# State-space layers with the residual in PSUM and smaller pieces; an expert layer with 24 places computed ahead

### Which function is being tuned?

```python
h = jnp.swapaxes(x, -1, -2)
for i in range(NLAYERS):                      # 4 layers
    z = layer_norm(h) * ln_scale[i] + ln_bias[i]
    y = irfft(rfft(u, n) * rfft(K, n), n)[..., :Lq] + D[:, None] * u   # K from 64 modes of each feature
    y = gelu(y)
    z = jnp.einsum('oh,bhl->bol', Wout, y) + bout[None, :, None]
    z1, z2 = jnp.split(z, 2, axis=1)
    h = z1 * sigmoid(z2) + h
...
topk_vals, topk_idx = jax.lax.top_k(x_flat @ Wg + bg + bias, 2)        # 8 experts, 64 -> 128 -> 64
combine = (one_hot(topk_idx, 8) * softmax(topk_vals)[..., None]).sum(axis=1)
h = relu(einsum('td,edh->teh', x_flat, W1) + b1)
y = einsum('teh,ehd->ted', h, W2) + b2
out = einsum('ted,te->td', y, combine)
```

### Which lines change?

The residual stays in banks 4 to 7 of PSUM through all four layers, and the matmul that turns and centres `gl` accumulates on it; ScalarE squares it from there and VectorE scales it from there into `uu`. The other matmuls of a layer share banks 0 to 3, with waits for the reads of those banks. Normalisation is done in quarters of the features, the products of the states in halves, each of which releases its matmuls; the order of quarters is 0, 2, 1, 3, and two of the four copies into `yy` go from VectorE to ScalarE. In the last stage the first-layer results have 24 places: 24 steps are computed before the loop, and the loop computes 16 steps ahead. GpSimd clears the memory and sets the ones of `x65`, released by the last layer's output matmuls; the weight loads have the same release.

```diff
+        def turned_tiles(t, u):
+
+            jp, c2 = u // 2, u % 2
+            return t[:, 16 * jp:16 * jp + 16].rearrange("p (jj g c) d -> p g jj c d", jj=2, c=2)[:, :, :, c2, :]
...
-        h8 = cut(16384, 8, 512)
+
+        HID, HID_AHEAD = 24, 16
+        h_low, h_high = cut(4096, 8, 512), cut(16384, 16, 512)
+
+        def hid(n):
+            i = n % HID
+            return h_high[:, i] if i < 16 else h_low[:, i - 16]
...
-            sp.wait_ge(s["us_out"], 1)
+            sp.wait_ge(s["y_ps"], 4 * NL)
...
-            pool.wait_ge(s["us_out"], 1)
+            pool.wait_ge(s["y_ps"], 4 * NL)
             pool.memset(wg32, 0.0).then_inc(s["zk_ready"], 1)
             pool.memset(b2d, 0.0).then_inc(s["zk_ready"], 1)
+            pool.memset(cut(14336, 512), 0.0).then_inc(s["cleared"], 1)
+            pool.memset(cut(12288, 2048), 0.0).then_inc(s["cleared"], 1)
+            pool.wait_ge(s["cleared"], 2)
+            pool.memset(w1e[64:128], 0.0).then_inc(s["cleared"], 1)
+            pool.memset(x65[64:128].rearrange("p t q -> p (t q)"), 1.0).then_inc(s["cleared"], 1)
...
             def squares(l, u):
-                act.wait_ge(s["cen_ready"], 12 + l * 4 + u + 1)
-                A(squares4[:, 8 * u:8 * u + 8], unit(us, u), ACT.Square).then_inc(s["sq_out"], 1)
+                act.wait_ge(s["gt_ps"], l * 4 + u + 1)
+                A(squares4[:, 8 * u:8 * u + 8].rearrange("p t d -> p (t d)"), ps[:, 4 + u, :], ACT.Square)\
+                    .then_inc(s["sq_out"], 1)
...
-                for k in range(4):
-                    act.wait_ge(s["y_ps"], l * 4 + k + 1)
-                    A(yg[:, 4 * k:4 * k + 4, :], ps[:, 4 + k, :].rearrange("p (g t) -> p g t", g=4),
+                for n, k in enumerate(Y_ORDER):
+                    act.wait_ge(s["y_ps"], l * 4 + n + 1)
+                    A(yg[:, 4 * k:4 * k + 4, :], ps[:, k, :].rearrange("p (g t) -> p g t", g=4),
                       ACT.Gelu_apprx_tanh).then_inc(s["yg_ready"], 1)
+                for n in (1, 3):
+                    k = Y_ORDER[n]
+                    act.wait_ge(s["t1_ps"], l * 4 + n + 1)
+                    A(yy[:, :, 16 * k:16 * k + 16].rearrange("p c h -> p h c"),
+                      ps[:, k, :].rearrange("p (h c) -> p h c", h=16), ACT.Copy).then_inc(s["yy_out_a"], 1)
                 for k in (0, 2):
                     act.wait_ge(s["t2_ps"], l * 4 + k + 1)
-                    A(yt[:, 512 * k:512 * k + 512], ps[:, 4 + k, :], ACT.Copy).then_inc(s["yt_out_a"], 1)
+                    A(yt[:, 512 * k:512 * k + 512], ps[:, k, :], ACT.Copy).then_inc(s["yt_out_a"], 1)
 
                 def gate(u):
                     act.wait_ge(s["z_ps"], l * 4 + u + 1)
-                    A(sg[:, u], ps[:, 4 + u, :], ACT.Sigmoid, bias=bcur[:, 1:2]).then_inc(s["sig_done"], 1)
+                    A(sg[:, u], ps[:, 2 * (u % 2) + 1, :], ACT.Sigmoid, bias=bcur[:, 1:2]).then_inc(s["sig_done"], 1)
...
-                if n >= 8:
-                    act.wait_ge(s["w2_ps"], (n - 8) // 2 + 1)
+                if n >= HID:
+                    act.wait_ge(s["w2_ps"], (n - HID) // 2 + 1)
                 e = (n // 2) % E1
-                A(h8[:, n % 8, :], ps[:, n % 3, :], ACT.Relu, bias=b1e[:, e:e + 1]).then_inc(s["hid_out"], 1)
+                A(hid(n), ps[:, n % 3, :], ACT.Relu, bias=b1e[:, e:e + 1]).then_inc(s["hid_out"], 1)
 
             act.wait_ge(s["s_in"], S4_IN + 16 * 7)
             for n in range(6):
                 hidden(n)
             act.wait_ge(s["small_in"], 3)
             A(lnw[:, 5], lnw[:, 4], ACT.Exp).then_inc(s["small_out"], 1)
-            hidden(6)
-            hidden(7)
-            for c in range(0, 8, 2):
-                act.wait_ge(s["ct_ps"], c + 1)
-                A(cmtp[0:24, 512 * c:512 * c + 512], ps[0:24, 3, :], ACT.Copy).then_inc(s["ct_out_a"], 1)
-            for n in range(8, 69):
-                if n < 64:
-                    hidden(n)
+            for n in range(6, 12):
+                hidden(n)
+            for c in range(8):
+                if c % 2 == 0:
+                    act.wait_ge(s["ct_ps"], c + 1)
+                    A(cmtp[0:24, 512 * c:512 * c + 512], ps[0:24, 3, :], ACT.Copy).then_inc(s["ct_out_a"], 1)
+                hidden(12 + c)
+            for n in range(20, HID):
+                hidden(n)
+            for n in range(HID - HID_AHEAD, 69):
+                if n + HID_AHEAD < 64:
+                    hidden(n + HID_AHEAD)
...
-            for k in range(4):
-                ins = mm(ps[:, 4 + k, :], turn, uu[:, 8 * k:8 * k + 8, :].rearrange("p t d -> p (t d)"))
+            for u in range(4):
+                for g in range(4):
+                    ins = pe.matmul(ps[:, 4 + u, P * g:P * g + P], turn, turned_tiles(uu, u)[:, g], start=g == 0,
+                                    stop=g == 3, skip_group_check=True)
                 ins.then_inc(s["turn_ps"], 1)
+
             def step(l, last=False):
...
                 def to_modes(k):
+                    pe.wait_ge(s["uu_ready"], l * 4 + k + 1)
...
-                pe.wait_ge(s["uu_ready"], l + 1)
                 pe.wait_ge(s["vt_in"], l * 16 + 16)
                 to_modes(0)
                 to_modes(1)
                 modes_turned(0)
                 to_modes(2)
                 modes_turned(1)
+                if past(l):
+                    pe.wait_ge(s["mean_out"], l)
                 to_modes(3)
                 modes_turned(2)
                 modes_turned(3)
...
+                pe.wait_ge(s["xa_out"], l * 4 + 4)
+                pe.wait_ge(s["re_out"], l * 4 + 4)
...
+                def from_modes(n, k):
+                    pe.wait_ge(s["st_ready"], l * 4 + n + 1)
...
-                from_modes(0)
-                from_modes(1)
-                gelu_turned(0)
-                from_modes(2)
-                gelu_turned(1)
-                from_modes(3)
-                gelu_turned(2)
-                gelu_turned(3)
-                pe.wait_ge(s["yy_out"], l * 4 + 4)
+                from_modes(0, Y_ORDER[0])
+                from_modes(1, Y_ORDER[1])
+                from_modes(2, Y_ORDER[2])
+                gelu_turned(0, Y_ORDER[0])
+                from_modes(3, Y_ORDER[3])
+                for n in range(1, 4):
+                    gelu_turned(n, Y_ORDER[n])
+                pe.wait_ge(s["yy_out"], l * 2 + 2)
+                pe.wait_ge(s["yy_out_a"], l * 2 + 2)
...
                 def turned_back(u):
                     pe.wait_ge(s["gl_ready"], l * 4 + u + 1)
                     for g in range(4):
-                        ins = mm(ps[:, u, P * g:P * g + P], gl[:, u, P * g:P * g + P], centring)
+                        ins = pe.matmul(ps[:, 4 + u, P * g:P * g + P], gl[:, u, P * g:P * g + P], centring,
+                                        start=False, stop=True, skip_group_check=True)
                     ins.then_inc(s["gt_ps"], 1)
 
 
                 def means():
                     for u in range(4):
                         for g in range(4):
-                            ins = mm(ps[:, 4, 8 * u + 2 * g:8 * u + 2 * g + 2], gl[:, u, P * g:P * g + P], meaning)
+                            ins = mm(ps[:, 3, 8 * u + 2 * g:8 * u + 2 * g + 2], gl[:, u, P * g:P * g + P], meaning)
                     ins.then_inc(s["mean_ps"], 1)
 
-                for jp in range(2):
-                    pe.wait_ge(s["yt_out_a"], l * 2 + jp + 1)
-                    pe.wait_ge(s["yt_out_d"], l * 2 + jp + 1)
-                    pe.nop().then_inc(s["wait_taken"], 1)
-                    z(2 * jp)
-                    z(2 * jp + 1)
-                for u in range(4):
+                pe.wait_ge(s["yt_out_a"], l * 2 + 1)
+                pe.wait_ge(s["yt_out_d"], l * 2 + 1)
+                pe.nop().then_inc(s["wait_taken"], 1)
+                z(0)
+                pe.wait_ge(s["yt_out_a"], l * 2 + 2)
+                pe.wait_ge(s["yt_out_d"], l * 2 + 2)
+                pe.nop().then_inc(s["wait_taken"], 1)
+                z(1)
+                pe.wait_ge(s["gl_ready"], l * 4 + 1)
+                pe.nop().then_inc(s["wait_taken"], 1)
+                z(2)
+                turned_back(0)
+                pe.wait_ge(s["gl_ready"], l * 4 + 2)
+                pe.nop().then_inc(s["wait_taken"], 1)
+                z(3)
+                for u in range(1, 4):
...
-            for n in range(8):
+            for n in range(12):
...
+                hidden(12 + c)
...
+            for n in range(20, HID):
+                hidden(n)
...
+            def residual(u):
+                return ps[:, 4 + u, :].rearrange("p (g jj o) -> p g jj o", g=4, jj=2)
+
+            def scaled(u, l):
+                gamma = lsb[:, bass.ds(l, 1), 0:1, :].broadcast_to([P, 4, 2, D])
+                return TT(turned_tiles(uu, u), residual(u), gamma, ALU.mult)
...
                 TS(lnw[:, 2], lnw[:, 1], 1.0 / D, EPS, ALU.mult, ALU.add).then_inc(s["ln_var"], 1)
+                if past(l):
+                    O(scaled(3, l))
```

(139 more changed lines are left out.)

6 lines of the change are left out of this document (2 added, 4 removed).

### What did one profiled run look like?

The page is one execution under the profiler, slowest core; times in us unless marked ns, Lnnn a source line. Parts: engine busy times, 40 slices in busy tenths (PEclk is TensorE's granted clock), DMA queues, the critical chain, the costliest instruction groups (busy, mean ns, idle before and its releaser), DMA issues. The chain is left out here.

```text
span 1132.8 us, 11917 instructions
## 1 busy us (share of the span) xinstructions
PE 727.2 (64%) x4615; PEld 379.3 (33%) x4615; DVE 840.9 (74%) x1110; ACT 614.7 (54%) x542; POOL 1.5 (0%) x8
## 2 busy tenths in 40 slices
PE   5521436675668547574993895468384847368998
PEld 2400112232333223233332332347363645232333
DVE  6789799899799899965546536767868686855443
ACT  5768599999999999961511121223122322132443
POOL 0000000000000000000000000000000000000000
PEclk9565668688779868886996698776676868688999
DMA  7886611422323223332003007646383900100000
GB/s 284 291 329 240 227 46 56 133 92 96 110 93 112 78 90 112 103 110 65 3 0 148 1 1 235 211 170 185 149 241 148 291 7 1 20 1 0 10 10 19
DMA packets 74265, 127.95 MB, mean 113 GB/s; under 512 B 24352, under 2 KB 58912, under 8 KB 70632
## 3 DMA queue, kind: packets, MB, share of 16 engines
q1 hardware_dynamic: 74216, 127.29, 33.6%
HBM read 92.26 MB, written 35.01 MB: 112 GB/s over the span
## 5 line engine op out<-in xcount | busy, mean ns | idle before, releaser
L857 PE MATMUL ps<-big 128*32 128x128 f32 (+7 forms) x1200 | 255.6, 491 | 30.7 <-DVE big L1826 19.7
L857 PEld LDWEIGHTS ps<-big 128*32 128x32 f32 (+6 forms) x1200 | 109.2, 176 | 165.0 <-issue 100.7
L1585 DVE TENSOR_TENSOR big<-big 128x4096 f32<-128x4096 f32 x32 | 140.2, 4419 | 16.7 <-ACT big L660 10.6
L653 ACT ACTIVATE big<-work,lnw,prm 128x1024 f32<-128x1024 f32 x128 | 146.7, 1229 | 0.4
L857 PE MATMUL ps<-big,amp 128*64 128x512 f32 x512 | 125.0, 645 | 0.0
L660 ACT ACTIVATE big<-big,cst 128x8192 f32<-128x8192 f32 x16 | 114.0, 7124 | 2.0 <-DVE big L1575 1.9
L857 PE MATMUL ps<-work 128*64 128x512 f32 (+2 forms) x192 | 72.4, 702 | 48.9 <-DVE work L1379 29.0
L857 PE MATMUL ps<-pos,cf 128*32 128x128 f32 x512 | 27.2, 345 | 116.2 <-ACT pos L669 115.9
L1572 DVE TENSOR_SCALAR big<-work,prm 128x1024 int32<-128x1024 f32 x128 | 94.0, 807 | 0.6
L830 ACT ACTIVATE big<-ps,big 128x512 f32<-128x512 f32 x64 | 43.8, 687 | 67.5 <-PE ps L857 67.3
L2006 DVE TENSOR_TENSOR big<-big,ps 128x512 f32<-128x512 f32 x64 | 44.0, 688 | 47.4 <-ACT big L830 47.1
(11 more groups left out here) (336 smaller groups left out, 1071.8 us busy)
## 6 DMA issues: line engine op xcount, KB each, us to landing
mode_tables_t<-big SPq DMA_DIRECT2D x16, 1024.0 KB, 5.5
pos<-mode_tables_t SPq DMA_DIRECT2D x32, 512.0 KB, 3.5
mode_tables<-pos SPq DMA_DIRECT2D x32, 512.0 KB, 2.6
big<-mode_tables_t SPq DMA_DIRECT2D x4, 4096.0 KB, 12.7
big<-mode_tables SPq DMA_DIRECT2D x4, 4096.0 KB, 12.3
big<-taps SPq DMA_DIRECT2D x4, 4096.0 KB, 26.3
pos<-rates_and_turns SPq DMA_DIRECT2D x16, 512.0 KB, 7.9
big<-rates_and_turns SPq DMA_DIRECT2D x4, 2048.0 KB, 13.5
```

The lines of the kernel that those rows point to most:

```text
L653: ins = A(eb[p][:, j, sc], xq[:, j], ACT.Exp, scale=prm[:, b, st + j, 9 + sc:10 + sc], bias=lsw[:, sc:sc + 1])
L857: return pe.matmul(out, lhsT, rhs, start=start, stop=stop)
L1585: TT(w, w, q, ALU.mult).then_inc(par["mul_done"][p], 1)
```

### How long did it take before?

| what | value |
|---|---|
| time, median of 3 runs | 1135.45 us (1132.79 to 1137.09) |
| profiled execution: its own time, its span | 1134.64 us, 1132.8 us |
| mean granted clock of TensorE | 0.789 of full |
| PE busy | 727.2 us (64%) |
| DVE busy | 840.9 us (74%) |
| ACT busy | 614.7 us (54%) |
| first variance step of the state-space layers | at 709.77 us |
| last residual written (DVE, L1925) | 966.55 us, lasting 2.50 us |
| clearing on DVE in the last stage (L1933, L1934, L1935, L1948) | 0.48, 1.76, 0.91, 3.47 us |
| first product of the expert loop (DVE, L2006) | at 1028.01 us |

### What was predicted before the run?

No engine is full in the changed stretches; waits at hand-overs between VectorE, TensorE and ScalarE bound them. Terms summed to 52 us, giving 1083 us; a few for new waits made it 1086 us, range 1070 to 1104 us.

### What happened to the run time?

Run time went down by 3.5%.

The changed kernel takes 1094.83 us (median of 4 runs, 1093.64 to 1096.43) where the kernel before took 1134.49 us (4 runs): a ratio of 0.9649, 95% interval 0.9625 to 0.9674. It is faster by about 40 us.

A forecast was written before the change was run, and what follows sets the result against it.

The forecast's parts named there:

- From the variance step to the scan: Normalisation in quarters: TensorE starts some 3 us sooner, VectorE spends 0.8 us more; about 2 us, four times: 8 us.
- The layer boundary: Projection to variance step: four residual sums go, putting the variance step about 5 us earlier, three times: 15 us.
- States to output: Scan's end to transposes of yy: half products, quarters feeding GELU, two copies on ScalarE; about 2.5 us, four times: 10 us.
- without a gap: Within the states' stretch: after half products, the quarters of states feed GELU with no idle time between them.
- Clearings: Memory clearings on VectorE (0.48, 1.76, 0.91 and 3.47 us) leave the path: 6.5 us.
- Expert loop: Sixteen more steps' first-layer work moves ahead of the loop: 14 us gained, about 5 us paid there, 9 us net.
- The rest of the layers: Last layer and small pieces: 4 us.
- the losses that were feared: Next layer's tables late, granted clock falling in denser layers: matmul stages up to twice as long, 16 us a layer, about 1147 us; slower 0.03.

### Why was the prediction right, and where its terms were off?

The forecast was a gain of 52 us by the sum, stated as 1086 us with a range of 1070 to 1104 us; the measured 1094.83 us lies in the range. The direction and the mechanism were right: the state-space layers are one chain of hand-overs between engines, and the change shortens the waits in it. That the total came so near is partly luck. The four terms that came out too large and one loss that was not forecast took 21 us away, and one term brought 8.7 us more than forecast; without this excess the kernel would have taken about 1103.5 us, at the very edge of the range. The gain of 40 us falls into 28 us in the layers and 12 us in the last stage, by the traces; with the last stage put back alone the kernel took 1106.2 us, which confirms it.

The main cause of the measured outcome is the early start of TensorE on the normalised input. With only the wait changed, so that TensorE again waits for the whole of it, the kernel took 1107.4 us: 12.6 us of the 40 us hang on that one wait. The traces agree: in the four layers together TensorE's first matmuls into modes start 12.3 us less behind the variance step than before (11.1 us against 23.4 us). The next parts are the expert loop with the work ahead (5.4 us net by the traces), the clearings off VectorE (6.7 us) and the layer boundary (9.4 us).

Term by term:

- **From the variance step to the scan: 8 us forecast, 16.7 us measured.** The forecast put TensorE's start 3 us sooner, which is what came (2.9 us behind the variance step instead of 5.95 us), and took off 0.8 us for VectorE's added work. The step that failed is this subtraction: VectorE's pieces did take 0.9 us longer in the second layer, but the copies of the modes wait for TensorE and not for them. The other 4.4 us lie behind TensorE's start and were not in the forecast. 3.8 us of them lie behind the start of the last transposes of the modes, where only copies remain. The traces put these down to the matmuls inside the chunk, which now wait until the copies of the modes are done and no longer run beside them: the last pair of these copies on VectorE takes 1.34 us in the second layer, where it took 2.57 us. No run tried this alone.
- **The scan: nothing forecast, 5.4 us lost.** That wait for the copies moved those matmuls over the start of the scan, where operations of 0.42 us took up to 2.8 us. Without these matmuls the stretch was 10.0 us shorter, so the kernel pays 10 us for running them there; the kernel before paid in both places, 4.7 us of it inside the scan (47.5 us against 42.8 us).
- **The layer boundary: 15 us forecast, 9.4 us measured.** The prediction named the sums as what goes. With the sums put back alone, the three boundaries grew by only 3.5 us; the rest of the 9.4 us came with the new order of gating, turning, squaring and scaling, about 2 us of it because one scaling now stands behind the variance step. By the traces two things of the change kept it from 5 us a boundary; neither was tried alone. The turn of the first part now stands before the last projection, and with two short waits it moves the end of the projections 1.4 us further from the second transposes (10.3 us behind their start, 8.9 us before). And the last gate, ready at 758.50 us in the first boundary, waits until 760.22 us behind a reduction, which itself waits for its square, and a scaling.
- **States to output: 10 us forecast, 4.6 us measured.** The failed step was "without a gap". VectorE's second half of products leaves TensorE idle for 1.1 to 1.3 us. In three of four layers its granted clock was still at the lower level, 0.50, when the gap came. In one of them it rose 0.4 us into the gap; in the other two it stayed low for another 3.9 us behind the gap, and those layers took 15.5 us instead of 13.8 us. With the first turn moved into the gap all four took 13.5 us, 9.4 us less than before the change, and the kernel 1088.8 us: that is nearly the whole of this term, and the gap is what it was short of. The 4.6 us are one draw: three other executions with the same code in this stretch gave 2.8, 6.6 and 3.1 us.
- **Clearings: 6.5 us forecast, 6.7 us measured.** GpSimd's clearings, 8 us from 918.60 us on, lie beside other work.
- **Expert loop: 9 us net forecast, 5.4 us measured.** Ahead of the loop the cost was 5.2 us (5 forecast). In the loop 10.6 us came, not 14: a step without its first-layer matmul was priced at 0.73 us from the first eight steps, but those have no second-layer matmuls. In the last sixteen four steps take 4.03 us, so a moved step saves 0.58 us and not 0.86 us.
- **The rest of the layers: 4 us forecast, 3 us measured.**

Of the losses that were feared one came in small. The tables of the next layer arrived in time: TensorE waits for no load in these layers. The granted clock did stay low in a stretch of two layers, which cost 3.5 us in all and not 16 us a layer; over the whole kernel its mean rose from 0.789 to 0.808.

### What carries over to other kernels?

In a chain of short hand-overs, release the consumer by the first piece of the producer's last step; here that wait alone was worth 12.6 us, and the pieces cost VectorE 0.9 us of extra work a layer. When a wait is added to protect a buffer, look at what the delayed work will now run beside: here it no longer slowed the copies, and slowed the scan by 5.4 us more. Price a step of a loop from steps that have all the other work of the loop in them, and where TensorE has just begun to work after a long rest, try filling an idle stretch of a microsecond in front of its next matmuls with any work of its own that is ready; here that gave 5 to 6 us.

### What did the runs show of the hardware?

Matmuls that load 128x32 weights and stream 128x128 moving data from SBUF slow VectorE's operations on SBUF that run beside them: operations of 0.42 us took up to 2.8 us while they lasted, and 0.42 us again when they had ended. Leaving them out took 10.0 us off the scan. It isn't the DMA: the last layer has no table to load at that time (busy share 0.02, against 0.87 in the first layer) and its first scan step was slow as well. The timeline of the changed kernel shows the slowest operation, in the first layer, and the start of the last layer's scan.

```profile
720.84 2.77 DVE L1916 TENSOR_TENSOR big<-big 128x256 f32<-128x256 f32 x1
...
892.79 1.06 DVE L1915 TENSOR_TENSOR big<-big 128x256 f32<-128x256 f32 x1
892.86 4.01 PE L1203 MATMUL ps<-big 128*32 128x128 f32 x128 [0.76 <-ACT big L805]
893.62 0.96 DVE L1916 TENSOR_TENSOR big<-big 128x256 f32<-128x256 f32 x1
...
894.62 1.03 DVE L1917 TENSOR_TENSOR big<-big 128x256 f32<-128x256 f32 x1
```

The Trainium skill, "SBUF — State Buffer", section "SBUF: two separate sides", says that on the engines' side only the pair of ports that VectorE shares with GpSimd causes contention, and that TensorE, ScalarE and VectorE's own pair of ports never wait on anyone. GpSimd did nothing at that time (0.00 us busy), so the measurement differs for these matmuls. Which property of them does it (the narrow weights, the spacing of the weights in memory, or the reversed moving data) was not tried.

The granted clock of TensorE in the two slow layers was at 0.50 in the idle stretch before the third quarter of states and 0.54 to 0.56 over the 4.2 to 4.3 us behind it, where in the first layer it was at 1.00 in both: the lower and the upper of its two levels, 1.2 and 2.4 GHz. The table of stretches of the changed kernel, first layer, second and third:

```profile
740.80:742.02 1.22, 0.00 (x0) 0.00 (x0) 1.18 (x3) 0.60 (x1) 0.00 (x0) 1.00 0.00 0
742.02:744.60 2.58, 2.58 (x68) 2.05 (x68) 2.48 (x6) 0.60 (x1) 0.00 (x0) 1.00 0.03 6
798.10:799.30 1.20, 0.11 (x4) 0.11 (x8) 1.16 (x3) 0.60 (x1) 0.00 (x0) 0.84 0.00 0
854.90:856.10 1.20, 0.10 (x8) 0.04 (x6) 1.16 (x3) 0.60 (x1) 0.00 (x0) 0.50 0.00 0
856.10:860.40 4.30, 4.30 (x68) 3.24 (x68) 2.85 (x6) 0.60 (x1) 0.00 (x0) 0.56 0.00 0
```

In the second layer the rise came inside the gap, 4.0 us behind the first matmul of the states, and the layer was fast. Over the five profiled kernels that keep this gap, the rise came either 3.2 to 4.4 us behind that first matmul (11 layers, 13.8 us each) or 8.0 to 9.3 us behind it (9 layers, 15.2 to 15.9 us), and never in between. What decides it was not settled: the same sequence of work gave two slow layers of four in the changed kernel, three of four with the last stage put back, three of four with TensorE waiting for the whole normalisation, one of four with the sums on VectorE, and none without the matmuls inside the chunk. The Trainium skill, "TensorE: Matmul & The Clock Gate", Part 1, says that the throttled state is the default and that activity releases it; the traces agree, since in the changed kernel the first two quarters of states, after an idle stretch of over 12 us, run at 0.50 to 0.54 in every layer.
